# Routing inside the second attention, and the experts' low half on VectorE

## The edit

The picking of two experts, the counting and the places are computed chunk by chunk (4 tiles) within the attention's steps. The rows are scattered two transfers a tile, eight tiles behind, into a list with a fixed region for each expert; the end of each region is cleared at the end, and a table says where each expert tile lies. The route phase is gone, and h stays in SBUF, so it is neither stored nor loaded again. The clearing of the packed input list (39 transfers in the earlier attention) is gone. In the experts the low half of block j-1 is computed on VectorE after the gated product of block j.

```diff
 (block1, sync)
+                pl.load(sp, a)
+                sp.wait_ge(zeroed, 1)
+                sp.wait_ge(pl.s_table, pl.FREE_AT)
+                for e in range(E1):
+                    r = sp.value_load(pl.first_free[0:1, e:e + 1], min_val=0, max_val=E1 * CAP - MT)
+                    sp.dma_start(a["rows0_in"][bass.ds(r, MT), :].rearrange("(p b) d -> p (b d)", b=2), zero[:, :]).then_inc(s_z, 16)
 (block1, gpsimd)
+                def scatter(k):
+                    q = k // U
+                    pool.wait_ge(pl.s_at.sem, pl.s_at.value(q, pl.SLOTS_AT - 1))
+                    for i in range(2):
+                        pool.indirect_dma_start(out=a["rows0_in"],
+                                                out_offset=bass.IndirectOffsetOnAxis(ap=slots[:, k, i:i + 1], axis=0),
+                                                in_=hr[:, k % HR, :], in_offset=None).then_inc(s_sc.sems[q % (HR // U)], 16)
...
-                    if b.real():
-                        after(pool, d_hn, b, None, core.pool_waits)
-                        nc.gpsimd.tensor_copy(b.of(hn), hr[:, b.k % U, :]).then_inc(d_kept.sem, 1)
+                    if 0 <= t.k - 8 < TILES:
+                        scatter(t.k - 8)
 (block1, vector)
+                def placed(q):
+                    top.gate(dve, q)
+                    dve.wait_ge(top.s_g.sem, top.s_g.value(q, 0))
+                    pl.vector(dve, q, ranks, q, slots, share)
...
-                        nc.vector.tensor_scalar(c.of(top.lg)[:, 0:8], bank("g")[:, 0:8], 1 / WS, None, ALU.mult)\
+                        nc.vector.tensor_scalar(top.lg[:, c.k % U, 0:8], bank("g")[:, 0:8], 1 / WS, None, ALU.mult)\
                             .then_inc(drained["g"].sem, 1)
+                        if c.k % U == U - 1:
+                            after(dve, drained["g"], c)
+                            top.pick(dve, c.k // U)
+                            pl.counted(dve, c.k // U)
+                        if c.k >= U and c.k % U == 1:
+                            placed(c.k // U - 1)
 
                 steps(dve, step, AHEAD, BEHIND)
-                after(dve, drained["g"], Tile(None, TILES - 1))
-                top.select(dve, 0)
-                dve.wait_ge(top.s_g.sem, top.s_g.value(0, 0))
-                nc.vector.tensor_copy(gates[:, :, :], top.gates[:, :, :])
-                nc.vector.tensor_copy(masks[:, :, :], top.mask[:, :, :])
+                placed(CHUNKS - 1)
+                pl.tables(dve, ranks, CHUNKS)
 (experts)
-            @block.gpsimd
-            def _(pool):
-                pool.sem_inc(s_ul.sem, NJ)
-
-                def low(c, j):
-                    pool.wait_ge(s_uh.sem, s_uh.value(c, j))
-                    nc.gpsimd.tensor_tensor(ul[:, j % SL, :], uu[:, j % SL, :], uh[:, j % SL, :], ALU.subtract)\
-                        .then_inc(s_ul.sem, 1)
...
+                def low(c, j):
+                    dve.wait_ge(s_uh.sem, s_uh.value(c, j))
+                    nc.vector.tensor_tensor(ul[:, j % SL, :], uu[:, j % SL, :], uh[:, j % SL, :], ALU.subtract)\
+                        .then_inc(s_ul.sem, 1)
...
                     for j in range(NJ):
                         gated(c, j)
+                        if j:
+                            low(c, j - 1)
...
+                    low(c, NJ - 1)
                     result(c, 1)
```

More of the change, by code:

```diff
@@ L1041, in low, with __init__, open, tile @@
             .then_inc(bk.drained(job), 1)
+class OneBank:
+    def __init__(self, core, name, out):
+        self.out, self.filled, self.emptied = out, core.sem(f"{name}_full"), core.sem(f"{name}_drained")
+    def open(self, dve):
+        dve.sem_inc(self.emptied, 1)
+    def tile(self, job):
+        return self.out
+    def full(self, job):
+        return self.filled
+    def drained(self, job):
+        return self.emptied
+    def n_full(self, c, job):
+        return job + 1
+    def n_free(self, c, job):
+        return job + 1
+    def n_out(self, c, job):
+        return job + 2
 CAP = TOKENS + MT
@@ L1254, in select, with pick @@
     def select(self, dve, c):
+        self.pick(dve, c)
+        self.gate(dve, c)
+    def pick(self, dve, c):
         nc, lg = self.core.nc, self.lg[:, :, 0:8]
@@ L1269, in select, with gate @@
         dve.wait_ge(self.s_sel.sem, self.s_sel.value(c, 0))
+    def gate(self, dve, c):
+        nc = self.core.nc
         dve.wait_ge(self.s_ex.sem, self.s_ex.value(c, 0))
@@ L1435, in ffn0_attn1 @@
         a_wd = core.sem("a1_w_done")
-        cleared = core.sem("a1_expert_rows_cleared")
         s_axn = Stage(core, "a1_xn_done", 1)
@@ L1539, in _ @@
                     dma(sp, d_yo, t, YO)
-                clears = 0
                 for i in range(a_first, a_last):
@@ L1543, in _ @@
                         weights(later_step(i)[0])
[L1544 to L1549, removed]
                 sp.wait_ge(ew.s_small.sem, ew.s_small.value(E1 - 1, 11))
                 sp.dma_start(a["scales"], ew.kept[:, :, :].rearrange("p e f -> p (e f)")).then_inc(ew.s_kept, 16)
-                sp.wait_ge(cleared, 16 * MTILES)
                 sp.wait_ge(ew.s_out, E1 * 16)
@@ L2193, in steps, with block1 @@
         step(Tile(None, k))
-def block1(core, a, hn, gates, masks):
+def block1(core, a, slot, share, tile_expert, tile_at):
     nc = core.nc
@@ L2206, in block1 @@
         XN = 6
+        HR = 4 * U
         wh = sb("b1_wh", [P, KD, NQ * HD], F16)
@@ L2225, in block1 @@
         xk = sb("b1_x_and_attention", [P, U, D], F32)
-        hr = sb("b1_hn_rows", [P, U, D], F32)
+        hr = sb("b1_hn_rows", [P, HR, D], F32)
         xh = sb("b1_xh", [P, 2, KD, P], F16)
@@ L2252, in block1 @@
         r2 = sb("b1_rms2", [P, U], F32)
-        top = TopTwo(core, "b1", sb, TILES)
+        zero = sb("b1_zero_rows", [P, 2 * D], F32)
+        slots = sb("b1_slots", [P, TILES, 2], I32)
+        top = TopTwo(core, "b1", sb)
+        pl = Places(core, "b1", sb, top)
+        pl.tile_expert, pl.tile_at, pl.packed = tile_expert, tile_at, slot
+        ranks = OneBank(core, "b1_rank", core.psum[7][:, 256:512])
         at = {"kv": 0, "q0": 1, "y": 2, "q1": 3, "tk": 4, "t0": 5, "t1": 6, "x": 7,
@@ L2283, in block1 @@
         d_x2h = Done(core, "b1_hn_high_done")
-        d_kept = Done(core, "b1_hn_kept")
+        s_sc = Loads(core, "b1_rows_scattered", HR // U, 2 * U)
+        s_z = core.sem("b1_ends_cleared")
         d_ha = Done(core, "b1_h_added")
         s_fill = core.sem("b1_constants_filled")
+        zeroed = core.sem("b1_zeros_filled")
         act_waits = core.sem("b1_scalar_waits_passed")
@@ L2308, in _ @@
                 sp.dma_start(g2[:, :], a["L1_ffn_g2"].partition_broadcast(P)).then_inc(loaded, 16)
+                pl.load(sp, a)
[4 more added lines that the diff above has]
+                    sp.dma_start(a["rows0_in"][bass.ds(r, MT), :].rearrange("(p b) d -> p (b d)", b=2), zero[:, :]).then_inc(s_z, 16)
+                sp.wait_ge(s_z, 16 * E1)
             @block.gpsimd
             def _(pool):
+                pool.memset(zero[:, :], 0.0).then_inc(zeroed, 1)
                 pool.wait_ge(loaded, 5 * 16)
+                def scatter(k):
[5 more added lines that the diff above has]
+                                                in_=hr[:, k % HR, :], in_offset=None).then_inc(s_sc.sems[q % (HR // U)], 16)
                 def sin_cos(t, heads, done):
@@ L2352, in step @@
                         sin_cos(f, slice(H, H + KVH), d_sink)
-                    if b.real():
-                        after(pool, d_hn, b, None, core.pool_waits)
-                        nc.gpsimd.tensor_copy(b.of(hn), hr[:, b.k % U, :]).then_inc(d_kept.sem, 1)
+                    if 0 <= t.k - 8 < TILES:
+                        scatter(t.k - 8)
                 steps(pool, step, AHEAD, BEHIND)
+                for k in range(TILES + BEHIND - 8, TILES):
+                    scatter(k)
+                for q in range(CHUNKS - HR // U, CHUNKS):
+                    pool.wait_ge(s_sc.sems[q % (HR // U)], s_sc.value(q // (HR // U)))
             @block.scalar
@@ L2420, in step @@
                         nc.scalar.copy(flat2(x2h[:, b.k % 2, :, :]), bank("x2")[:, 0:D]).then_inc(d_x2h.sem, 1)
+                    if t.k >= 6 and t.k % U == 2:
+                        top.scalar(act, t.k // U - 1)
                 steps(act, step, AHEAD, BEHIND)
-                top.scalar(act, 0)
             @block.vector
@@ L2436, in _ @@
                 dve.wait_ge(s_fill, 3)
+                pl.start(dve)
+                ranks.open(dve)
+                def placed(q):
+                    top.gate(dve, q)
+                    dve.wait_ge(top.s_g.sem, top.s_g.value(q, 0))
+                    pl.vector(dve, q, ranks, q, slots, share)
                 def extremes(t):
@@ L2520, in step @@
                         after(dve, d_rms, b)
-                        nc.vector.scalar_tensor_tensor(hr[:, b.k % U, :], xk[:, b.k % U, :], r2[:, k4], g2[:, :], ALU.mult, ALU.mult)\
```

(96 more changed lines are left out.)

## What the kernel has to compute

```python
h = hidden_states + o @ qgroup(w_o).T          # o: attention over 8 query and 2 key/value heads
hn = rms(h, g2).reshape(T, D)
logits = hn @ w_gate.T
probs = jax.nn.softmax(logits, axis=-1)
tv, ti = jax.lax.top_k(probs, TOPK)            # 2 of 8 experts
tv = tv / jnp.sum(tv, axis=-1, keepdims=True)
rw = jnp.zeros((T, E), hn.dtype).at[jnp.arange(T)[:, None], ti].set(tv)
for e in range(E):
    up = jax.nn.silu(hn @ qgroup(w1[e]).T) * (hn @ qgroup(w3[e]).T)
    moe = moe + rw[:, e:e + 1] * (up @ qgroup(w2[e]).T)
return h + moe.reshape(B, S, D)
```

## Where the time went without the edit

| what | value |
|---|---|
| time, median of 3 | 2453.79 us (2447.2 to 2461.28) |
| profiled execution | 2457.56 us, span 2455.8 us |
| busy, whole span | PE 1730.5, DVE 1500.7, ACT 1262.7, POOL 1384.6 us |
| stretch 1400 to 1500 (attention) | PE 89.58, DVE 86.33, ACT 67.28, POOL 80.53 us, granted clock 1.00 |
| stretch 1750 to 1800 (route) | PE 0, DVE 0, ACT 0, POOL 38.10 us, clock 0.50 |
| stretch 2000 to 2200 (experts) | PE 191.18, DVE 71.07, ACT 97.21, POOL 69.86 us, clock 1.00 |
| stretch 2350 to 2456 (mostly combine) | PE 10.58, DVE 35.24, ACT 5.48, POOL 66.86 us |
| waits, 1250 to 1650 | ACT for DVE b_minus_max 68.3, ACT for DVE b_x_and_attention 55.8, POOL for DVE b_rsum 45.1 us |
| small vector operations of 4 to 8 elements, 1250 to 1650 | mostly 163 to 191 ns |
| expert blocks | 273; matmuls start 0.11 us apart, 10 in up and 6 in down |

### Profiler output for the unedited kernel

How to read it: one execution, slowest core, us unless ns; L and a number is a source line. 1 busy time by engine, 2 the same in 40 slices (tenths; PEclk the granted TensorE clock), 3 DMA queues, 4 the chain that set the end, 5 groups by cost and what they waited for, 6 DMA issues and landing times. The chain is left out here.

```text
span 2455.8 us, 51052 instructions
## 1 busy us (share of the span) xinstructions
PE 1730.5 (70%) x16952; PEld 1326.0 (54%) x16953; DVE 1500.7 (61%) x3140; ACT 1262.7 (51%) x3131; POOL 1384.6 (56%) x1546
## 2 busy tenths in 40 slices
PE   3889985546547727783488888886019999999940
PEld 1567674334436615562266666664018888888830
DVE  3677764888876667768588888885103333333323
ACT  2667663467646747763366666664014444444420
POOL 5556455476754578840477888874643333333356
PEclk9899997767768969996699999998559999999975
DMA  4666552413446542312000000000346111111134
GB/s 122 179 172 176 157 140 58 168 62 119 168 143 211 184 141 86 126 64 81 7 1 1 1 1 1 1 1 1 151 151 259 38 38 38 38 43 34 38 140 147
DMA packets 150402, 226.43 MB, mean 92 GB/s; under 512 B 78288, under 2 KB 105168, under 8 KB 143696
## 3 DMA queue, kind: packets, MB, share of 16 engines
q1 hardware_dynamic: 125168, 165.87, 21.0%
q0 software_dynamic: 13824, 37.77, 4.8%
q10 hardware_dynamic: 11232, 20.45, 2.5%
HBM read 114.15 MB, written 109.90 MB: 91 GB/s over the span
## 5 line engine op out<-in xcount | busy, mean ns | idle before, releaser
L2829 POOL TENSOR_TENSOR ex_ul<-ex_u,ex_uh 128x256 f16<-128x256 f32 x273 | 183.3, 672 | 365.7 <-ACT ex_uh L2868 365.7
L2918 DVE SCALAR_TENSOR_TENSOR ex_u<-ex_silu,ex_scales,bank 128x256 f32<-128x256 f32 x273 | 131.0, 480 | 232.9 <-ACT ex_silu L2863 172.5
L2868 ACT CAST ex_uh<-ex_u 128x256 f16<-128x256 f32 x273 | 110.4, 405 | 204.3 <-DVE ex_u L2918 192.9
L988 POOL TENSOR_SCALAR ew_stage<-ew_stage,ew_lowest,ew_highest 128x128 f32<-128x128 f32 x216 | 187.0, 875 | 45.0 <-ACT ew_stage L980 34.1
L219 PE MATMUL bank<-ex_weights,ex_uh 128*128 x546 | 149.0, 273 | 23.9 <-POOL ex_ul L2829 23.8
L2863 ACT ACTIVATE ex_silu<-bank,ex_scales 128x256 f32<-128x256 f32 x273 | 129.3, 474 | 67.8 <-PE bank L221 65.6
L2982 PE MATMUL bank<-ex_xh,ex_weights 128*128 128x256 f16 x546 | 149.7, 274 | 8.5 <-SPq L2819 6.2
L2319 POOL TENSOR_TENSOR b_sin_part<-b_qkv,b_cos_sin 128x128 f32<-128x128 f32 (+1 forms) x128 | 134.7, 1073 | 27.9 <-ACT b_qkv L2378 25.4
L2983 PE MATMUL bank<-ex_xl,ex_weights 128*128 128x256 f16 x546 | 149.4, 274 | 0.0
L219 PE MATMUL bank<-ex_xh,ex_weights 128*128 128x256 f16 x546 | 149.4, 274 | 0.0
L220 PE MATMUL bank<-ex_xl,ex_weights 128*128 128x256 f16 x546 | 149.4, 274 | 0.0
(11 more groups left out here) (444 smaller groups left out, 6320.7 us busy)
## 6 DMA issues: line engine op xcount, KB each, us to landing
qr<-a_qr SPq DMA_DIRECT2D x32, 1024.0 KB, 4.8
ew_stage<-in_L_ffn_w SPq DMA_DIRECT2D x24, 896.0 KB, 6.2
wx<-ew_turned SPq DMA_DIRECT2D x8, 2240.0 KB, 10.0
ex_weights<-wx SPq DMA_DIRECT2D x8, 2240.0 KB, 8.9
a_srel<-qr SPq DMA_DIRECT2D x64, 256.0 KB, 4.7
f_xn<-routed_rows SPq DMA_DIRECT2D x39, 256.0 KB, 2.9
expert_rows_out<-f_silu_and_u SPq DMA_DIRECT2D x39, 256.0 KB, 2.3
expert_rows_in<-f_zero_rows SPq DMA_DIRECT2D x39, 256.0 KB
```

The costliest lines, as they stand in the source:

```text
L988: self.core.nc.gpsimd.tensor_scalar(x, x, self.col(self.lo, j)[:, g:g + 1], self.col(self.hi, j)[:, g:g + 1], ALU.max, ALU.min).then_inc(s ...
L2829: nc.gpsimd.tensor_tensor(ul[:, j % SL, :], uu[:, j % SL, :], uh[:, j % SL, :], ALU.subtract)\
L2918: nc.vector.scalar_tensor_tensor(uu[:, j % SL, :], sil[:, j % SL, :], sc[:, j // FB, FB + j % FB:FB + j % FB + 1], bk.tile(("p", j))[:, MT ...
```

## On the chip

Run time went up by 1.1%.

The changed kernel takes 2480.73 us (median of 4, 2477.49 to 2485.98) against 2456.07 us of the kernel before on the same chip (median of 4): a ratio of 1.0106, with a 95% interval of 1.007 to 1.0142. It is slower by about 25 us. The profiled execution took 2477.49 us, with a span of 2475.3 us.

A forecast was written before the change was run, and what follows sets the result against it. VectorE, busy 85% of the attention's steady part, was taken to come near to setting the pace there. 2454 - 90 (hole) + 35 (attention) + 40 (experts) = 2439 us; predicted 2440 us, range 2390 to 2490.

The forecast's parts named there:

- about 90 us of the routing's hole go: Between second attention and experts: TensorE's idle stretch of about 120 us shrinks to about 30 us, saving about 90 us.
- part of the attention's vector work is absorbed: Attention, VectorE: 39 us of added small instructions in seven chunks, partly absorbed by idle time and partly stretched, cost 35 us.
- the scatters fit GpSimd's waits: Attention, GpSimd: a tile's two scatters replace a copy and fit the engine's waits; no cost was counted for them.
- the stretching beside GpSimd is small: Attention: VectorE operations beside a busy GpSimd can be stretched; this was counted within the 35 us, with no separate size.
- the slack of the low half is just used up: Experts: low half on VectorE loses its 1.1 us slack; 10 us in blocks, 15 at row turns, 15 at pair ends.
- the final gathers stay: After the experts' last result: the final gathers stay as they are, with no time gained or lost.
- The side named as the strongest other way: Experts: low half 0.3 us late every block, 80 us, 110 with turns; attention 50; kernel near 2520 us; no separate chance.

## Looking back

### Why the prediction was wrong

The prediction was 2440 us, 2390 to 2490 us, with faster as the likeliest side (0.50). The time of 2480.73 us lies in the range but on the other side: slower by 1.06%, where 0.6% faster was forecast. Its sum was 90 us saved, 35 us lost in the attention and 40 us lost in the experts. Measured by the traces it was 84, 56.1 and 53.5 us, with 6 us won elsewhere.

**The main cause of the slower time** is that the routing, moved into the attention, and the low half (the subtraction that gives the second half-precision part of the gated product), moved to VectorE, cost 109.6 us on paths that set the pace, more than the 83.9 us that vanished with the separate routing. In the attention VectorE sets the pace, and its busy time rose by 48.1 us and its idle time by 8.0 us, which is the whole 56.1 us. In the experts it is the low half's place in VectorE's order, and this alone is enough to turn the sign. With the low half put directly behind its own gated product, still on VectorE, the experts took 525.6 us instead of 582.0 and the kernel 2422.28 us, 1.1% faster than before. With it back on GpSimd they took 534.1 us and the kernel 2431.45 us.

**That about 90 us of the routing's hole go (the stretch between attention and experts in which TensorE stands idle): right.** From the last logits to the first SiLU it fell from 127.1 to 43.2 us.

**That part of the attention's vector work is absorbed: wrong, the first failed step.** The forecast took 39 us of small instructions (30 a chunk at 0.17 us, which make 5.1 us and not the 5.5 it wrote) down to 35 us by VectorE's 15% of idle time. With only the scatters taken out of the loop the attention took 481.9 us, with the picking and the places out too 437.0 us: they cost 44.9 us. Their vector instructions take 42.0 us of that with the gaps between them, so all of it was passed on. The idle time was that of a chain in which VectorE waits for the others and they for it: it was 77.7 us in the attention before and 85.7 us in the changed one.

**That the scatters fit GpSimd's waits: wrong, the second failed step and the larger miss in the attention.** The forecast put them at nothing; the attention is 15.6 us shorter when they alone are moved behind it (497.5 to 481.9 us). In place of a copy of 0.4 us a tile has two scatters of about 1.1 us and gaps of up to 0.3 us. GpSimd did have waits, 45.1 us ahead of the probabilities in 27 tiles of the kernel before. But 12.1 of the 15.6 us are VectorE's own: with the scatters in the loop its instructions last longer. An instruction on 128x4 elements that takes 0.66 us in most tiles took 2.48 us in five of 27, where it started under a scatter and ended with the GpSimd product behind it; without the scatters in the loop it never did.

**That the stretching beside GpSimd is small: right for the added instructions, wrong for the old ones.** Those with two SBUF inputs took 0.66 to 0.70 us in the loop and 0.18 to 0.22 us behind it, some 1.2 us a chunk with the mask's comparison (three instructions). The Trainium skill, SBUF — State Buffer, section Who interferes with whom, says that a vector instruction with two SBUF inputs contends with a GpSimd instruction that reads SBUF, and that a reduction never does. The trace agrees: the reduction took 187 ns in the loop and 186 ns behind it. The instructions that were in the attention before, though, were busy for 373.9 us in place of 363.7.

**That the slack of the low half is just used up: right in kind, but a term was put at nothing: the third failed step.** The forecast counted only waits of the down products for the low half, 40 us. Those grew by 28.2 us: 9.8 at the ends of pairs (a pair is two expert tiles, 14 blocks, one pass of the loop), where 15 were forecast, and 18.4 in the blocks, where 25 were. Another 31.8 us arose before up products, which don't read the low half. (The two make 6.5 us more than the 53.5 us by which the experts grew, as more weight loads overlap.) When a down product stalls, TensorE's sequencer loses its lead over the array, and the register load of the next tile's expert with what follows, about 1.4 us, no longer hides behind queued products. A gap of 0.24 us before became 1.06 us. With that load moved ahead of one down product the gaps before up products fell from 50.8 to 13.3 us, but the experts gained only 18.1 us: most of the rest came back ahead of the down product behind the load. It began 0.56 us after its low half was ready, and one that really waits for the low half begins 0.14 us after it, so the register load was still open. The Trainium skill, Advanced Engine Details and Errata, section Sequencer and Instruction Queues, says that engine instructions are queued and wait there while the sequencer carries out control instructions itself. The trace agrees: in the kernel before, the load began at 2073.8 us and the array's weight loads went on until 2074.92 us.

**That the final gathers stay: right** (92.6 and 91.1 us after the last result), though h is no longer loaded.

**The side named as the strongest other way** had the low half late by 0.3 us in every block, 2520 us. It pointed the right way, by a steady lateness that the trace doesn't show: of the 14 blocks of a pair five wait 0.13 to 0.26 us (medians), the end of a pair 1.91 us instead of 1.43, the others not at all.

### What to carry to other kernels

When work moves to another engine, its place in that engine's order counts, not only its duration: directly behind their producer the 273 subtractions left the experts at 525.6 us, one gated product later at 582.0 us. An engine at 86% busy in a loop where all wait for it has no idle time to give; charge it in full for each added instruction. Charge it too for what the neighbour's added work does to its old instructions: the scatters on GpSimd cost 12.1 us on VectorE. Where the sequencer of TensorE loads registers in a loop, a stall just ahead of the load lays it open; one product earlier won 18.1 us here, and placing it further ahead was not run.

### What the runs showed of the hardware that was not expected

- Stalls of 0.25 and 0.18 us at two down products exposed 0.8 us more in front of the next up product (1.06 us against 0.24), since the register load (0.31 us) and what follows it until the first product take about 1.4 us, which are hidden only as long as the sequencer runs ahead.
- A vector instruction on 128x4 elements with one input took 2.48 us when it started under a scatter of GpSimd; it ended only when the GpSimd product of 1.92 us that followed the scatter had ended.
- The subtraction of 128x256 takes 419 ns on VectorE and 672 ns on GpSimd. The shorter one gave the slower kernel, by the wait ahead of it.
- A subtraction of 128x4 elements took 700 ns beside GpSimd's arithmetic and 179 ns where GpSimd only issued scatters.
